# Decoder layer on one core: projection, rotation and split of batches 2 and 3 moved into the attention of the batch in front

## The chip, the cores and the metric

The kernel runs on one core of a Trainium2 chip. The metric is the device time in microseconds of one execution. The engines of the core have queues of their own, each of which runs in order: TensorE (PE, matmuls), VectorE (DVE), ScalarE (ACT), GpSimd (POOL) and SyncE (SP, which here only issues transfers). They wait for one another by semaphores.

## The reference

Input x is 4 batches of 256 tokens of width 256, with a context of width 128. Three sublayers follow, each with a residual and a layer norm:

```python
# 1: differential attention, 32 query heads, 8 key heads, width 8, causal
q1, q2 = split(x @ wq.T); k1, k2 = split(x @ wk.T); v = x @ wv.T
q1, k1, q2, k2 = rope(...)                 # angles of theta 10000
attn = (softmax(q1 k1' * s) - lam_full * softmax(q2 k2' * s)) @ v * (1 - LAMBDA_INIT)
x = layernorm(x + attn @ wo.T)
# 2: x mixed by the attention of the context with itself
energy = (ctx Wq' + bq)(ctx Wk' + bk)'
x = layernorm(x + x @ softmax(energy))
# 3: rmsnorm, attention with 16 query and 4 key heads of width 128 and rope, residual,
#    rmsnorm, mixture of 8 experts of width 512, the best 2 for each token
x = layernorm(x + ffn(x))
```

## The kernel before

Every batch goes through a *front* (sublayers 1 and 2) and a *back* (the attention and the choice of experts of sublayer 3); the experts run at the end over the tokens of all batches. The work is cut into steps, and one list, `ORDER`, holds all of them: `("F", b, step, n)` for a step of batch b's front, `("B", b, step, n)` for the back, and `("M", ...)` for the experts. Each engine walks through this same list and issues what the step holds for it. So the list sets the order on every queue, and a step that is moved in it moves on all engines. `f_` and `k_` write steps of front and back.

The steps of a front that matter here:

- `proj` and `rope`: matmuls of the two tiles of 128 tokens with the 704 columns of the query, key and value weights (L767, in `project1`, both tiles in step `proj`). DVE multiplies by the rotation tables out of PSUM (`rope1_products`, L1254 to L1257) and copies the values (L1259); `proj` holds the products of tile 0, `rope` those of tile 1.
- `split`: fp32 is cut into three bf16 parts. POOL adds the two products (L2002), ACT casts to the high part `hib` (L1754), POOL subtracts (L2004), ACT casts the middle part `midb` (L1759), POOL makes the low part `lob` (L2006). The three POOL instructions stand together in its queue.
- `pack`: the three parts are laid side by side in `qpack` and `kpack`, by DVE (L1268, L1279) in batches 0 (first tile), 2 and 3, by ACT (L1770, L1781) in batch 1 and the second tile of batch 0.
- `kt`, `qt`: TensorE turns the packs with an identity (L791), ACT and DVE copy the result to `KT` and `QT` (L1803, L1808, L1301, L1306).
- `max` 0 to 23: scores with the causal mask (L832, L835) and their row maxima on DVE (L1314). `packmax`, `mx`: each half of the maxima is split and turned (L845) and goes by DMA from SP (L668) into spare rows of `QT`, so that the next scores come out with the maximum subtracted.
- `sTa`, `sTb` for each of 8 groups: transposed scores (L863 to L878), whose exponentials ACT makes (L1793); `pv`: product with the values (L891, L894), copied by DVE to `OT` (L1351); `ot`: turned back (L905) and divided by the sums. Then `at`, `wo`, `x1`, `a2t`, `x1t`, `xm`, `x2` finish sublayers 1 and 2. `x1` and `x2` need a power from POOL (L2013).

In a back, `n1`, `t1`, `v3` and ten steps `p3` make the projections. A `p3` is 8 matmuls for two heads (L987), a swap of halves on ACT (L1860, L1861), a product on DVE (L1477), a product and a sum on POOL (L2025, L2029). `s3`, `e3`, `pt3`, `pv3` are its attention, `wo3` the output projection, `n2` to `scatter` the choice of experts.

PSUM has 8 banks. Most front steps take a pair of banks in turn, (0, 2, 4) at first and only (0, 2) once a back has started; one-bank steps of the front take 6 and 7, the back 4 and 5. `Banks` counts fills and releases: a step waits until the step that held its bank before has been read. Batches 1, 2 and 3 share the buffers of set X, batch 0 uses set Y.

`handover(b, ...)` writes the steps between the attention of batch b and the maxima of batch b + 1, `maxima_beside` the first twelve maxima with steps of the back among them, and `attention13` the exponentials of batch 2 or 3 together with the back attention of batch 0 or 1. `WARM` lists the steps in front of which TensorE runs matmuls of zeros (L751), 42 of them in the first handover.

## Time and profile before

| | |
|---|---|
| runs, us | 842.09, 839.51, 838.9; median 839.51 |
| profiled execution, us | 839.72, of which span 838.0 |
| busy share of the span | PE 87%, DVE 58%, ACT 42%, POOL 33% |
| mean granted clock of TensorE | 0.964 |
| exponentials of batch 1 start | 135.1 us |
| handover to batch 2 | 181.4 to 258.4 us |
| exponentials of batch 2, with the back attention of batch 0 | 258.4 to 334.8 us |
| handover to batch 3 | 334.8 to 422.6 us |

Times in rows are microseconds from the start of the span. "Busy" leaves out waiting. A granted clock of 1.00 is 2.4 GHz, of 0.50 it is 1.2 GHz; values between are a mean of both over a stretch. In a row of instructions in order of time, x8 is how many instructions it merges, and the brackets give how long the engine had been idle before it and what ended that. A row's duration has the tail of the last instruction in it, so the next row often starts before it ends.

### The profile page before, as it was taken

Reading aid. Unit: us, or ns where it says so; the run is one execution under the profiler, and the core shown is the slowest. Engines: PE = TensorE matmul, PEld = TensorE weight load, DVE = VectorE, ACT = ScalarE, POOL = GpSimd, SP = SyncE. Lnnn points to the kernel's source line nnn. Section 1 sums busy time; section 2 is a strip of 40 time slices with the busy share of each in tenths; the row PEclk is TensorE's granted clock in tenths of the full one; section 3 lists DMA queues with packets and bytes.
Section 4 is the critical chain, followed back from the end, with each engine's and each line's share of the span. In section 5 each row is a group of like instructions: output and inputs, shape, how many; then the busy total and the mean of one; then the engine's idle time right before and its main releaser. Section 6 shows DMA issues by size and latency. Waiting matters only on the chain.

```text
span 838.0 us, 12777 instructions
## 1 busy us (share of the span) xinstructions
PE 729.7 (87%) x4663; PEld 485.1 (58%) x4663; DVE 485.7 (58%) x1130; ACT 348.9 (42%) x713; POOL 277.4 (33%) x284
## 2 busy tenths in 40 slices
PE   9779888997887999978779989779889899899995
PEld 4424333344643555865535558668778675788884
DVE  7688665546685644767656353556654345974422
ACT  4375344533414565222345641146564204742221
POOL 2120000007414233503841322346763234543221
PEclk9999999999889999979999999999999999999999
DMA  9940003020000000000000000330004431111104
GB/s 240 229 83 2 9 4 152 23 80 16 11 7 3 2 3 1 13 1 1 27 3 4 1 2 1 117 109 26 1 1 151 173 104 58 50 60 51 39 32 156
DMA packets 31261, 42.86 MB, mean 51 GB/s; under 512 B 3744, under 2 KB 22944, under 8 KB 30944
## 3 DMA queue, kind: packets, MB, share of 16 engines
q1 hardware_dynamic: 28080, 33.51, 13.7%
q0 software_dynamic: 2976, 8.17, 3.1%
q8 instruction: 39, 0.64, 0.3%
q10 hardware_dynamic: 144, 0.36, 0.1%
q14 instruction: 22, 0.18, 0.1%
HBM read 27.00 MB, written 14.63 MB: 50 GB/s over the span
## 4 chain that ended last, share of the span: by engine, by line
PE 59%; DVE 21%; ACT 7%; issue 5%; POOL 4%; DMA 2%; SPq 2%; DVEq 0%; ACTq 0%; POOLq 0%
DVE negmX L1314 6%; PE psK L1160 4%; PE psK L1049 4%; PE psA L891 3%; PE psS L835 2%; PE psS L1192 2%; PE psS L1194 2%; PE psS L1193 2%; PE psK L987 2%; PE psK L1031 2%; PE psS L987 2%; PE psS L832 2%; PE psS L767 2%; PE psS L1049 2%; PE psA L1049 2%
## 5 line engine op out<-in xcount | busy, mean ns | idle before, releaser
L1314 DVE TENSOR_REDUCE negmX<-psS 128x4 f32<-128x1024 f32 (+1 forms) x62 | 74.6, 1220 | 22.5 <-PE psS L835 21.7
L1793 ACT ACTIVATE PTX<-psS 128x1024 f32<-128x1024 f32 x66 | 66.1, 1035 | 27.6 <-PE psS L865 24.6
L2033 POOL TENSOR_TENSOR rc3Y<-sm3Y,neg 128x4 f32<-128x4 f32 x24 | 24.3, 1012 | 132.6 <-ACT P3Y L1873 126.8
L1873 ACT ACTIVATE P3Y<-psK,mx3Y 128x128 f32<-128x128 f32 x96 | 39.1, 420 | 69.8 <-DVE mx3Y L1494 69.8
L2025 POOL TENSOR_TENSOR rbY<-rbY,rope3s 128x512 f32<-128x512 f32 x30 | 38.5, 1282 | 71.5 <-ACT rbY L1861 71.4
L2013 POOL TENSOR_TENSOR rstd<-var,neghalf 128x2 f32<-128x2 f32 x8 | 5.6, 706 | 144.8 <-DVE var L1382 144.6
L2029 POOL TENSOR_TENSOR QK3Y<-raY,rbY 128x512 f32<-128x512 f32 x30 | 40.0, 1333 | 7.3 <-DVE raY L1477 3.3
L987 PE MATMUL psK<-nTY,wq 128*128 128x256 f32 x144 | 37.3, 410 | 4.2 <-DVE raY L1477 4.2
L2055 POOL DMA_INDIRECT xg<-xs_dram,gidx x23 | 27.5, 1196 | 39.9 <-DVE xel L1656 33.1
L835 PE MATMUL psS<-maskb,identb 128*128 128x256 bf16 (+1 forms) x156 | 39.2, 336 | 0.0
L2061 POOL DMA_INDIRECT y_dram<-ysb,yslot x23 | 23.6, 1027 | 41.5 <-ACT ysb L1923 37.2
L1160 PE MATMUL psK<-ew,hT 128*128 x152 | 35.9, 380 | 0.9 <-ACT hT L1916 0.9
L832 PE MATMUL psS<-KTX,QTX 64*128 64x128 bf16 (+1 forms) x332 | 26.1, 261 | 11.6 <-DVE negmX L1314 10.0
L1351 DVE COPY OTX<-psA 128x512 f32<-128x512 f32 x24 | 16.6, 691 | 31.2 <-PE psA L894 31.2
L1666 DVE TENSOR_TENSOR hid<-sil,psS 128x512 f32<-128x512 f32 x19 | 13.1, 687 | 37.0 <-PE psS L1194 36.0
L987 PEld LDWEIGHTS psK<-nTY,wq 128*128 128x128 f32 x144 | 28.7, 206 | 9.4 <-DVE raY L1477 5.3
L1860 ACT COPY rbY<-psK 64x512 f32<-64x512 f32 x22 | 12.8, 582 | 48.9 <-PE psK L987 41.5
L1477 DVE TENSOR_TENSOR raY<-psK,rope3s 128x512 f32<-128x512 f32 x22 | 15.1, 691 | 28.0 <-ACT rbY L1861 28.0
L1049 PE MATMUL psK<-wo,QK3Y 128*128 128x256 f32 x128 | 30.7, 396 | 0.4 <-DVE QK3Y L1499 0.4
L1194 PE MATMUL psS<-ew,xeh 128*128 x76 | 30.1, 396 | 0.0
L832 PEld LDWEIGHTS psS<-KTX,QTX 64*128 64x128 bf16 x332 | 10.1, 99 | 34.2 <-DVE negmX L1314 18.1
L1160 PEld LDWEIGHTS psK<-ew,hT 128*128 128x128 f32 x152 | 27.5, 190 | 4.1 <-issue 1.1
(516 smaller groups left out, 1919.5 us busy)
## 6 DMA issues: line engine op xcount, KB each, us to landing
ew<-in_e SPq DMA_DIRECT2D x24, 512.0 KB, 7.0
xs_dram<-zrow SPq DMA_DIRECT2D x1, 8256.0 KB, 42.4
wq<-in_w3q SPq DMA_DIRECT2D x1, 2048.0 KB, 10.4
wo<-in_w3o SPq DMA_DIRECT2D x1, 2048.0 KB, 8.3
yg<-y_dram SPq DMA_DIRECT2D x8, 256.0 KB, 4.7
...
```

The lines of the kernel that those rows point to most:

```text
L832: mm(o[:, a, j - j0, :], F.QT[half, q_at(s, j), t * P:(t + 1) * P], F.KT[half, s * G1 + (j * 2) // REP1, 0:keys], start=(j == j0), stop=Tr ...
L835: last = mm(o[:, a, :, keys - P:keys], identb[:], maskb[:].unsqueeze(1).broadcast_to([P, pairs, P]), start=False, stop=True, skip_group_ch ...
L987: last = mm(one(banks.of(name))[:, a * T:(a + 1) * T], w[:, k, n * P:(n + 1) * P], bk(b).nT[:, k, :], start=(k == 0), stop=(k == DT - 1))
L1049: last = mm(one(banks.of(name))[:, 0:D], bk(b).QK3[:, G3 + h, t * P:(t + 1) * P], wo3[:, h, :], start=(h == 0), stop=(h == H3 - 1))
L1160: last = mm(o[:, 0:D], hT[:, i % 2, f * P:(f + 1) * P], w[:, 2048 + f * D:2048 + (f + 1) * D], start=(f == 0), stop=(f == FT - 1))
L1194: last = mm(o, xeh[:, i % 2, rows], wl[:, lo + k * F:lo + (k + 1) * F], start=False, stop=(k == DT - 1))
L1314: empty(v.tensor_reduce(fr(b).negm[:, half, t, :, s, j:j + pairs], two(banks.of(name)).rearrange("p (a j k) -> p a j k", a=2, j=pairs), AX ...
L1793: empty(a_.activation(F.PT[:, (3 * g + c) % PTN, :], two(banks.of(name)), ACT.Exp, scale=HD1 ** -0.5), name)
L1873: ins = a_.activation(S.P3[:, i, a, lo:hi], scores[:, lo:hi], ACT.Exp, bias=S.mx3[:, i, 2 * t + k:2 * t + k + 1], accum_out=S.sm3[:, i, 2 ...
L2025: p_.tensor_tensor(S.rb[:, i], S.rb[:, i], rope3s[:, 1, :].unsqueeze(1).broadcast_to([P, 2, T]), ALU.mult)\
L2029: p_.tensor_tensor(S.QK3[:, 2 * n:2 * n + 2, :], S.ra[:, i], S.rb[:, i], ALU.add).then_inc(summed3[b], 1)
L2055: p_.indirect_dma_start(xg[:, i % 4, :], None, xs_dram[:, :], bass.IndirectOffsetOnAxis(ap=gidx[:, i:i + 1], axis=0))\
```

## The change

The functions `handover` and the old `maxima_beside` go. Four things change.

First, `ahead(b, g)` puts the steps `proj`, `rope`, `split` and the new steps `mid` and `packk` of batch b behind group g of the attention of batch b - 1: `attention1(1, ...)` for batch 2, `attention13(2, 0)` for batch 3. For batches 1 to 3 `proj` holds tile 0 alone, on TensorE too, and `rope` tile 1. Step `split` has the high cast on ACT and all three POOL instructions, `mid` the middle cast.

Second, the packing is cut up: `packk` packs the keys (DVE), `pack` the queries, tile 0 on DVE and tile 1 on ACT. A step `pads` clears the unused columns of `qpack` and moves the values from a new buffer `early_values` to `Vx`, once the last `pv` of the batch in front has read it.

Third, what is left of a handover is written out in `whole_order`: the maxima of the first half begin earlier, and `a2t`, `x1t`, `xm`, `x2`, the norms and projections of the backs stand among them.

Fourth, set X gets a layout in which the early buffers don't lie over what the batch in front still uses: one turn of `rt1X`, and `rt2X` inside the accumulator of the last tiles. The entries of `WARM` for `(1, "at")`, `(1, "wo")` and `(2, "kt")` go. In `first_two`, tile 1 of batch 1 is projected four maxima later.

```diff
+def ahead(b, g):
+    return f_(b, *({0: ["proj", ("split", 0)], 1: [("mid", 0)], 3: [("rope", 1), ("split", 1)], 4: [("mid", 1)], 5: [("packk", 0)]} if b == 2 else
+                   {4: ["proj", ("split", 0)], 5: [("mid", 0)], 7: [("rope", 1), ("split", 1), ("packk", 0)], 8: [("mid", 1)]}).get(g, []))
...
-    head1 = {1: ["proj"], 3: [("rope", 1), ("split", 0)], 7: [("split", 1)], 11: [("packmax", 0), ("pack", 0)], 13: [("kt", 0)],
+    head1 = {1: ["proj"], 3: [("split", 0)], 7: [("rope", 1), ("split", 1)], 11: [("packmax", 0), ("pack", 0)], 13: [("kt", 0)],
...
-    order += handover(1, [(0, ("p3", 0)), (0, ("p3", 1)), (0, ("p3", 2)), (0, ("p3", 3)), (0, ("p3", 4)), (0, ("p3", 5)), ()])
-    order += maxima_beside(2, [k_(0, ("p3", n)) for n in range(6, NP3)], [])
+    order += f_(2, "pads", ("kt", 0), ("pack", 0), ("pack", 1)) + f_(1, ("ot", G1 - 1)) + f_(2, ("packk", 1)) + k_(0, ("p3", 0)) + f_(2, ("qt", 0)) + f_(1, "at")
+    order += k_(0, ("p3", 1)) + f_(2, ("kt", 1)) + f_(1, "wo", "x1") + k_(0, ("p3", 2)) + f_(2, ("qt", 1))
...
+    order += k_(1, "n1") + f_(3, "pads", ("kt", 0), ("pack", 0), ("pack", 1)) + k_(0, ("pv3", NC3 - 1)) + k_(1, "n1 scale") + f_(2, ("ot", G1 - 1)) + f_(3, ("packk", 1))
+    order += k_(1, "t1") + k_(0, ("wo3", 0)) + f_(3, ("qt", 0)) + f_(2, "at") + k_(0, ("wo3", 2)) + f_(3, ("kt", 1)) + k_(1, ("p3", 0)) + f_(2, "wo", "x1")
+    order += k_(0, ("wo3", 1)) + f_(3, ("qt", 1))
...
             def rope1_products(b, t):
                 F, name = fr(b), (b, "proj", t)
+                if b and b * TT + t > TT:
+                    dve.wait_ge(low1, b * TT + t)
                 banks.wait_filled(dve, name)
...
+                if b < 2:
+                    empty(v.tensor_copy(F.Vx[:, t, :, 0:HD1], ps[:, 640:704].rearrange("p (g d) -> p g d", d=HD1)), name)
+                else:
+                    empty(v.tensor_copy(early_values[:, t, :], ps[:, 640:704]), name)
...
+            def pads(b):
+                F = fr(b)
+                banks.wait_filled(dve, (b - 1, "pv", G1 - 1))
+                v.memset(F.qpack[:, :, :, 48:SLOT], 0.0).then_inc(late_pads, 1)
+                v.tensor_copy(F.Vx[:, :, :, 0:HD1], early_values[:].rearrange("p t (g d) -> p t g d", d=HD1))
```

TensorE at the end of the attention of batch 1, before (OTX is the output to be turned, nTY the normalised rows for the heads, warmb the zeros):

```order
L972 MATMUL psK<-wv,nTY 128x512 x2
L905 MATMUL psA<-ident,OTX 128x128 x4
L767 MATMUL psS<-wqkv,xTsX 128x512 x2
L767 MATMUL psS<-wqkv,xTsX 128x192 x2
L767 MATMUL psS<-wqkv,xTsX 128x512 x2
L767 MATMUL psS<-wqkv,xTsX 128x192 x2
L987 MATMUL psK<-nTY,wk 128x256 x4
L905 MATMUL psA<-ident,OTX 128x128 x4
L987 MATMUL psK<-nTY,wk 128x256 x4
L751 MATMUL psA<-warmb 128x512 x6
L914 MATMUL psA<-ident,att1X 128x128 x4
```

The same place in the changed kernel, up to the first maximum of batch 2 (L845):

```order
L918 MATMUL psA<-ident,OTX 128x128 x4
L804 MATMUL psS<-identb,kpackX 128x128 x16
L918 MATMUL psA<-ident,OTX 128x128 x4
L1002 MATMUL psK<-nTY,wk 128x256 x4
L804 MATMUL psS<-identb,qpackX 128x128 x32
L927 MATMUL psA<-ident,att1X 128x128 x4
L1002 MATMUL psK<-nTY,wk 128x256 x4
L804 MATMUL psS<-identb,kpackX 128x128 x16
L937 MATMUL psA<-wo,tTX 128x256 x4
L1002 MATMUL psK<-nTY,wq 128x256 x4
L804 MATMUL psS<-identb,qpackX 128x128 x32
L845 MATMUL psS<-KTX,QTX 128x128 x8
```

The projection (L767) and the zeros are gone from here, and the turn of the packed keys stands where the projection stood.

ACT at groups 0 to 2 of the exponentials of batch 1, before (PTX is what the exponentials write, mrowX the maxima of the second half):

```order
L1793 ACTIVATE PTX<-psS 128x1024
L1793 ACTIVATE PTX<-psK 128x1024
L1793 ACTIVATE PTX<-psS 128x1024
L1798 COPY tTY<-psA 128x512
L1793 ACTIVATE PTX<-psS 128x1024
L1793 ACTIVATE PTX<-psK 128x1024
L1793 ACTIVATE PTX<-psS 128x1024
L1814 COPY mrowX<-psS 96x256
```

and after:

```order
L1837 ACTIVATE PTX<-psS 128x1024
L1837 ACTIVATE PTX<-psK 128x1024
L1837 ACTIVATE PTX<-psS 128x1024
L1842 COPY tTY<-psA 128x512
L1795 CAST hibX<-rt1X 128x640
L1837 ACTIVATE PTX<-psK 128x1024
L1837 ACTIVATE PTX<-psS 128x1024 x2
L1858 COPY mrowX<-psK 96x256
L1800 CAST midbX<-rt1X 128x640
```

The high cast of batch 2's first tile stands ahead of the exponentials of group 1, the middle cast behind them.

POOL at the same stage, before (rstd is the power of a layer norm of batch 0, rstdb that of the back):

```order
L2006 TENSOR_TENSOR lobX<-rt1X,midbX 128x640
L2013 TENSOR_TENSOR rstd<-var,neghalf 128x2 x2
L2022 TENSOR_TENSOR rstdb<-varb,neghalf 128x2
L2025 TENSOR_TENSOR rbY<-rbY,rope3s 128x512
L2029 TENSOR_TENSOR QK3Y<-raY,rbY 128x512
```

and after:

```order
L2052 TENSOR_TENSOR lobX<-rt1X,midbX 128x640
L2048 TENSOR_TENSOR rt1X<-rt1X,acc 128x640
L2050 TENSOR_TENSOR rt1X<-rt1X,hibX 128x640
L2052 TENSOR_TENSOR lobX<-rt1X,midbX 128x640
L2059 TENSOR_TENSOR rstd<-var,neghalf 128x2
L2048 TENSOR_TENSOR rt1X<-rt1X,acc 128x640
L2050 TENSOR_TENSOR rt1X<-rt1X,hibX 128x640
L2052 TENSOR_TENSOR lobX<-rt1X,midbX 128x640
L2059 TENSOR_TENSOR rstd<-var,neghalf 128x2
L2068 TENSOR_TENSOR rstdb<-varb,neghalf 128x2
```

Each power of batch 0's layer norms now stands behind a whole block of three.

## Rows read from the trace of the kernel before

**Rows 1.** Windows by stage: length, busy us of each engine, granted clock, DMA

```profile
131.00:181.40 50.40, 45.72 (x330) 19.40 (x323) 24.47 (x87) 26.06 (x30) 2.12 (x3) 0.97 0.27 96
181.40:230.20 48.80, 39.65 (x242) 27.88 (x242) 30.61 (x78) 17.59 (x23) 25.89 (x20) 0.93 0.04 12
230.20:258.40 28.20, 21.65 (x140) 11.86 (x140) 19.98 (x26) 6.02 (x13) 9.55 (x9) 0.88 0.03 8
258.40:334.80 76.40, 70.67 (x546) 38.60 (x547) 40.16 (x83) 42.90 (x104) 21.71 (x25) 0.98 0.01 2
334.80:375.90 41.10, 36.40 (x234) 29.97 (x232) 26.88 (x82) 10.73 (x11) 12.26 (x9) 0.90 0.03 7
375.90:422.60 46.70, 36.56 (x201) 23.48 (x201) 31.12 (x58) 14.15 (x27) 28.91 (x25) 0.94 0.04 13
```

**Rows 2.** TensorE in order of time, first handover: start, length, instruction, idle before

```profile
200.25 3.19 PE L751 MATMUL psS<-warmb 128*128 128x512 bf16 x14
...
212.25 1.09 PE L914 MATMUL psA<-ident,x1X 128*128 128x128 f32 x4 [4.08 <-DVE x1X L1387]
...
216.55 3.72 PE L751 MATMUL psS<-warmb 128*128 128x512 bf16 x14
...
238.36 0.61 PE L832 MATMUL psS<-KTX,QTX 64*128 64x256 bf16 x4 [2.50 <-DVE negmX L1314]
...
258.37 0.44 PE L863 MATMUL psS<-QTX,KTX 64*128 64x512 bf16 x2 [1.12 <-DMA QTX<-mrowX]
```

**Rows 3.** Chain that ended last, in order of time: start, us, what

```profile
46.67 2.41 ACT qpackX L1770 x2
...
181.59 4.74 PE psS L767 x16
...
390.19 1.73 PE psK L987 x8
```

**Rows 4.** DVE in order of time: rotation, pads, packing, copy to KT

```profile
184.00 0.82 DVE L1254 TENSOR_TENSOR rt1X<-psS,rope1s 128x640 f32<-128x640 f32 x1 [1.25 <-PE psS L767]
...
185.54 0.21 DVE L1259 COPY VxX<-psS 128x64 f32<-128x64 f32 x1
...
198.60 0.48 DVE L1265 MEMSET qpackX<- 128x512 uint32 x1
...
199.60 1.48 DVE L1268 COPY qpackX<-midbX 128x1024 bf16<-128x1024 bf16 x1
...
212.03 1.21 DVE L1301 COPY KTX<-psS 128x2048 bf16<-128x2048 bf16 x1
...
216.11 0.39 DVE L1279 COPY kpackX<-hibX 128x128 bf16<-128x128 bf16 x3
...
357.32 0.42 DVE L1268 COPY qpackX<-midbX 128x1024 bf16<-128x1024 bf16 x1
```

**Rows 5.** POOL in order of time: power, split, a normalisation

```profile
163.19 0.70 POOL L2013 TENSOR_TENSOR rstd<-var,neghalf 128x2 f32<-128x2 f32 x1 [15.53 <-DVE var L1382]
...
191.98 1.60 POOL L2002 TENSOR_TENSOR rt1X<-rt1X,rt2X 128x640 f32<-128x640 f32 x1
194.41 1.40 POOL L2004 TENSOR_TENSOR rt1X<-rt1X,hibX 128x640 f32<-128x640 f32 x1 [0.83 <-ACT hibX L1754]
...
313.00 1.01 POOL L2033 TENSOR_TENSOR rc3Y<-sm3Y,neg 128x4 f32<-128x4 f32 x1 [5.47 <-ACT P3Y L1873]
```

**Rows 6.** ACT in order of time: swap, high cast, an exponential of the back

```profile
188.09 0.58 ACT L1860 COPY rbY<-psK 64x512 f32<-64x512 f32 x1 [6.31 <-PE psK L987]
...
193.60 0.72 ACT L1754 CAST hibX<-rt1X 128x640 bf16<-128x640 f32 x1 [4.34 <-POOL rt1X L2002]
...
311.14 0.37 ACT L1873 ACTIVATE P3Y<-psK,mx3Y 128x128 f32<-128x128 f32 x1 [2.94 <-DVE mx3Y L1494]
```

**Rows 7.** The page's costliest group: count, busy us, mean ns, idle before and releaser

```profile
L1314 DVE TENSOR_REDUCE negmX<-psS 128x4 f32<-128x1024 f32 (+1 forms) x62 | 74.6, 1220 | 22.5 <-PE psS L835 21.7
```

**Rows 8.** POOL in order of time, split of batch 1's first tile

```profile
38.66 1.40 POOL L2004 TENSOR_TENSOR rt1X<-rt1X,hibX 128x640 f32<-128x640 f32 x1 [3.35 <-ACT hibX L1754]
```

161 lines of the change are left out of this document (91 added, 70 removed).

## The prediction

> **What bounds the kernel now.** I began with the windows of each engine [rows 1], cut where the program changes stage. The reader is to see two kinds of stretch. In 131 to 181.4 us (exponentials of batch 1), in 258.4 to 334.8 and in the one after 422.6, TensorE is busy for 45.7 of 50.4 us and 70.7 of 76.4: matmuls bound them. Between them lie the two handovers to the next batch, 181.4 to 258.4 us and 334.8 to 422.6 us. There TensorE is busy 39.65 + 21.65 = 61.3 of 77.0 us and 36.4 + 36.56 = 73.0 of 87.8 us, and the clock granted to it is below 1: 0.93 and 0.88 in the first, 0.90 and 0.94 in the second. The first batch-2 maximum is the cut at 230.2. TensorE's instructions in order of time show what it waits for [rows 2]: 4.08 us for x1, 2.50 us for a maximum, 1.12 us for the DMA of the maxima; and two rows of 14 warm-up matmuls, 3.19 and 3.72 us long, that multiply zeros into a bank nobody reads. So a handover is a chain: projection, rotation on DVE, split between POOL and ACT, packing, turning, copy to KT and QT, twelve maxima, their DMA, exponentials.
>
> What a perfect handover would save follows from these rows. First: 15.7 us of waits, 42 warm-up matmuls (28 at the 0.22 us of the row at 200.25, and the last 14 in 3.7 us, about 9.8 us), and 0.07 x 48.8 + 0.12 x 28.2 = 6.8 us lost to the clock, together 32.3 us. Second: 14.8 us of waits and 0.10 x 41.1 + 0.06 x 46.7 = 6.9 us of clock, 21.7 us. The projections are no saving: 4.74 us a batch, two tiles of 2.37 us [rows 3], are paid where they go.
>
> **Step 1, the exponentials of batch 1 get longer.** Two tiles of projection: +4.7 us in a stretch that TensorE bounds. Beside them stand new instructions in queues that run in order. (a) Each tile holds a pair of banks until DVE has read it: 1.75 us from the start of the first product to the end of the values' copy [rows 4]; the third scores matmul behind it takes that pair, and comes only 1.3 us later, so it waits 0.6 us twice. (b) On ACT the cast to hib now stands ahead of three exponentials, and it waits for POOL's sum. ACT is late by about 3 us there; three pairs of banks and ACT's slack (26.1 busy of 50.4 us [rows 1]) cover that. (c) POOL runs sum, difference and low part as one block (1.5, 1.4 and 1.4 us [rows 5]), and the middle cast between the last two comes after the exponentials of that group. The norm's power (0.70 us [rows 5]) of batch 0 stands behind the block on POOL, DVE waits for it, and behind that wait stand the copy of the values to OT and with it TensorE's turn of OT. Counted through from 135.1 us, the turn after `wo` is 1.2 us later against its predecessor than now, the one after `xm` 1.0 us. Sum of the step: 4.7 + 1.2 + 1.2 + 1.0, less 0.6 of waits that exist now, **+7.5 us**.
>
> **Step 2, the first handover gets shorter.** Let T be the end of the turn of OT 6, which is 181.4 now. DVE clears the pads (2 x 0.48 us), moves the values, copies K into KT (1.21) and packs half of the queries (1.2 us when nothing disturbs it; its second copy takes 0.42 alone and 1.48 beside POOL's work) [rows 4]. By T+5 both are done, since rotation and split are long over. ACT packs the other half (2.41 us for two copies [rows 3], and 0.6 for the third by its size, 3.1 us) from T+2.1 to T+5.3. TensorE meanwhile turns K, turns OT 7 and makes one pair of heads (1.73 us [rows 3]), and waits some 1.7 us. Then query turns, `at`, heads, second K turn, `wo`, heads, query turns: all ready when their turn comes, until it waits 2.1 us for the last copy to QT. The first maximum starts at T+17.2 instead of T+48.8.
>
> From there to the exponentials it takes longer than now, since a2t, x1t, xm and seven pairs of heads are woven in: 27 us of matmuls, about 22.5 us of DVE up to the last maximum (twelve at 1.15 us; the group's mean is 1.22 with its tail [rows 7]). DVE takes its work in order, and the rotation product of a pair of heads waits for ACT's swap (2 x 0.58 us [rows 6]), so maxima wait that are already there. Counted through, the last maximum ends at T+45.8, the pack of the maxima 1.2 us later, and from there to the first exponential scores it is 5.9 us (ACT's swap and evacuation, then the DMA that the scores at 258.37 wait for now [rows 2]). Together 35.7 us against 28.2 now. With the warm-ups gone and gaps of 2.1 and 3.9 us left, I add 3 us of slow clock: the stretch with the wait of 2.50 us ahead of 238.36 [rows 2] is granted 0.88 now [rows 1], which is 3.4 us. So the handover is 17.2 + 35.7 + 3 = 55.9 us instead of 77.0: **-21.1 us**.
>
> **Step 3, the second handover.** In the exponentials of batch 2 one tile goes ahead of group 5 (+2.4 us). There are only two pairs of banks there, so the second scores matmul waits for the rotation: +1.25 us. ACT's cast waits for POOL's sum, but ACT idles 2.94 us ahead of a normalised exponential [rows 6]; POOL's block pushes its own normalisation (now at 313.00 [rows 5]) back by 3.6 us, and the turn that needs it comes 5 us after it. Both are covered. Sum +3.6 us. The second tile goes ahead of group 8 (+2.4 us). Then DVE becomes late: rotation 1.75, keys packed in 1.2 us (twelve copies, three of them in 0.39 [rows 4]) or up to 2.7 beside POOL's sum, three copies, norm of the back, pads, copy of K, pack, copy, norm scale. TensorE stands in front of the turn of the normalised rows (t1) for about 5.5 us, ahead of 14 us of output projection that it could do now. Counted through from 329.8 us, the first maximum comes at 365.6 + 3.6 = 369.2 instead of 375.9, -6.7 us. From there to the exponentials of batch 3: 39 us of matmuls against 33 now, since output projection, xm, t2 and logits come later; with DVE at 32 us and the same in-order waits I get 48.9 instead of 46.7 us, and 2 us of slow clock after the long wait. Sum of the step: -6.7 + 2.2 + 2.0 = **-2.5 us**.
>
> **Step 4, the start.** The second tile of batch 1's projection moves behind four maxima. Now POOL's chain sets the pace there: the difference at 38.66 waits for ACT's cast [rows 8], and low part and second sum follow. The difference comes 1.2 us earlier, but the second sum, that could start near 42.3 now, waits for a rotation that ends near 42.7: **+0.5 us**.
>
> Parts that cost nothing: the transfers of the next x, which wait for the projection's banks, are issued earlier than now and are small; the move of buffers of set X and of the products to the accumulator's tail adds no wait in the order, since those tiles are written later. The first maximum of batch 3's successor does not exist, so the last 415 us stay.
>
> **The sum**, against the profiled execution's 839.72 us: +7.5 - 21.1 - 2.5 + 0.5 = -15.6, so **824 us**. The median of the runs shown is 839.51, 0.2 us from that execution.
>
> What I have not seen, bounded from both sides: the clock without warm-ups is worth between 0 and 6.8 us in the first handover (what it loses now) if it stays as it is, and, at worst, all its matmuls at 1.2 GHz (below; 61.3 us busy less 9.8 of warm-ups, 6.8 of slow clock and the 4.7 of the projection moved leave 40.0; adding up its matmuls one by one I had 40.6, which I take). The in-order waits of DVE among the maxima cost between 0 (matmuls alone bound: 27 and 39 us instead of 35.7 and 48.9) and what I counted plus again as much. The wait at t1 is between 0 and 7 us.
>
> **A rule that speaks against the change.** The rows: 14 warm-ups take 3.19 us at 200.25 and 3.72 at 216.55, behind the wait of 4.08 us [rows 2]; the first are at 2.4 GHz, some of the second at 1.2. The Trainium skill (TensorE: Matmul & The Clock Gate, section "What's actually happening") says the same the other way round: the throttled state is the default, and activity releases it. By that rule the 42 removed warm-ups are a loss wherever real work does not take their place; the trace agrees that a long wait is followed by slow matmuls.
>
> **Rivals.**
> 1. *The handovers fall to their matmuls.* For it: DVE is busy 58 of 87.8 us in the second and 50.6 of 77.0 in the first, so no other engine is full, and the swap may be quicker than my count. Half of the waits left in the first (55.9 - 40.6 = 15.3 us) and the second (21.7 - 2.5 = 19.2 us) don't arise: 824 - 7.7 - 9.6 = 807 us. Against it: DVE's queue is in order.
> 2. *No gain.* The chain was not late, only moved: the casts and POOL's block hold the exponentials (four casts of 0.72 us [rows 6] behind 1.75 us of rotation and 1.55 of sum, four middle casts of 0.72), 4 x (1.75 + 1.55 + 0.72) = 16 us that I cover with banks, less 3 that the count already holds: +13 us, 837 us. For it: two pairs of banks only in batch 2. Against it: ACT's share of 0.52 to 0.56 in both stretches.
> 3. *Slower, by the clock.* Without warm-ups TensorE falls to 1.2 GHz early in each handover and never leaves it, since waits of about 2 us recur. In the first, 40.6 us of matmuls at half speed are 81 us and outlast every wait: 81 + 7.5 against 77.0, +11.5 instead of -13.6. That alone gives 849 us. It decides from 16 us of extra slow time, that is from 32 us spent at the low clock. For it: the granted clock of 0.88 to 0.94 in both handovers now, warm-ups and all [rows 1]. Against it: my gaps are fewer than now.
>
> **Chances.** Forecast (816 to 832) 0.45; rival 1 0.23; rival 2 0.15; rival 3 0.11; the rest, 0.06, falls between. The range 805 to 839 leaves out about 0.1 at either end. A change of 0.5% (4.2 us) is about what a measurement of this kernel can tell. Faster: forecast, rival 1, a quarter of rival 2 and part of the rest, 0.75; no change 0.13; slower 0.12.
>
> **What would show it.** In the changed profile: exponentials of batch 1 from first scores to the turn of OT 6 53.8 us instead of 46.3; the first maximum of batch 2 17 us after that turn; waits for x1 gone from the list of the first handover; a wait of 4 us or more at t1 in the second, and the two handovers (first exponential scores) 13.6 and then another 2.5 us earlier than now. I am wrong if the clock in the handovers is below 0.85, if exponentials wait on hib for more than 2 us of TensorE's time, or if the maxima run at TensorE's own pace.

## The result, and the profile after

| | before | after |
|---|---|---|
| median of the runs, us | 841.14 (838.90 to 842.66, 6 runs) | 829.17 (826.09 to 830.91, 6 runs) |
| profiled execution, us | 839.72 | 830.91 |
| its span, us, and mean granted clock | 838.0, 0.964 | 829.2, 0.961 |

The ratio is 0.9846, with a 95% interval of 0.9816 to 0.9877: the changed kernel is 1.5% faster, 12 us by the medians. The forecast was 824 us, range 805 to 839. The two profiles stand only 8.8 us apart, since the profiled execution of after is the slowest of its six; why is read below.

Windows of after, with the columns of [rows 1]. The cuts are the first exponential scores of batch 1, the turn of the keys of batch 2, the first maximum of batch 2, its first exponential scores, the two tiles of projection of batch 3, the first maximum of batch 3 and its first exponential scores.

```profile
138.06:190.74 52.68, 47.32 (x328) 20.72 (x328) 26.96 (x94) 28.07 (x34) 10.82 (x9) 1.00 0.20 69
190.74:208.74 18.00, 13.53 (x139) 12.06 (x136) 15.10 (x42) 12.85 (x14) 8.43 (x7) 0.99 0.06 16
208.74:246.40 37.66, 30.89 (x183) 20.92 (x184) 24.56 (x38) 10.68 (x21) 18.21 (x16) 0.91 0.02 6
246.40:292.02 45.62, 41.02 (x333) 21.59 (x333) 27.85 (x48) 25.46 (x62) 11.07 (x14) 1.00 0.01 2
292.02:320.18 28.16, 26.51 (x190) 15.43 (x189) 11.79 (x32) 17.02 (x42) 12.16 (x13) 1.00 0.01 2
320.18:357.34 37.16, 30.50 (x225) 25.32 (x224) 22.72 (x73) 13.57 (x16) 10.99 (x10) 0.95 0.02 7
357.34:410.02 52.68, 42.53 (x236) 28.85 (x237) 34.12 (x71) 14.17 (x27) 24.74 (x21) 0.93 0.04 12
```

The exponentials of batch 1 take 52.7 us (46.3 before), the first handover 18.00 + 37.66 = 55.7 instead of 77.0, at a granted clock of 0.99 and 0.91 instead of 0.93 and 0.88. So from the first exponential scores of batch 1 to those of batch 2 it is 108.3 us instead of 123.2: -14.9. From there to the exponentials of batch 3 it is 163.6 instead of 164.3 us: -0.6. Inside these the first maximum of batch 3 comes 110.9 us behind the scores of batch 2 instead of 117.5, and the stretch from it to the exponentials of batch 3 takes 52.7 us instead of 46.7. What being ahead won there, 6.6 us, the work put among the maxima took back.

TensorE of after in order of time, what is left of waits (compare [rows 2]):

```profile
155.37 0.66 PE L918 MATMUL psA<-ident,OTX 128*128 128x128 f32 x4 [1.77 <-DVE OTX L1384]
...
174.73 0.66 PE L918 MATMUL psA<-ident,OTX 128*128 128x128 f32 x4 [1.07 <-DVE on L1394]
...
195.49 1.95 PE L804 MATMUL psS<-identb,qpackX 128*128 128x128 bf16 x32 [1.52 <-DVE qpackX L1299]
...
208.74 0.61 PE L845 MATMUL psS<-KTX,QTX 64*128 64x128 bf16 x8 [2.94 <-DVE QTX L1339]
...
237.05 0.39 PE L845 MATMUL psS<-KTX,QTX 64*128 64x256 bf16 x4 [2.02 <-DVE negmX L1347]
...
330.66 0.55 PE L1034 MATMUL psK<-ident,P3Y 128*128 128x128 f32 x3 [4.29 <-DVE QK3Y L1538]
...
336.51 0.63 PE L927 MATMUL psK<-ident,xnbY 128*128 128x128 f32 x4 [0.96 <-DVE xnbY L1498]
```

The 4.08 us for x1 and both rows of 14 warm-ups are gone. In the second handover a wait of 4.29 us is new. It does not stand at the turn of the normalised rows (336.51), where the prediction put one, but 5.9 us earlier: the second half of the last turn of P3 needs a bank that DVE must first copy out. What DVE does meanwhile, and POOL beside it:

```profile
324.49 1.74 DVE L1291 COPY kpackX<-hibX 128x128 bf16<-128x128 bf16 x3
...
326.96 1.42 DVE L1291 COPY kpackX<-lobX 128x128 bf16<-128x128 bf16 x1
...
329.92 0.68 DVE L1538 COPY QK3Y<-psK 128x512 f32<-128x512 f32 x1
```

```profile
324.52 1.55 POOL L2048 TENSOR_TENSOR rt1X<-rt1X,acc 128x640 f32<-128x640 f32 x1 [1.98 <-DVE acc L1274]
326.91 1.42 POOL L2050 TENSOR_TENSOR rt1X<-rt1X,hibX 128x640 f32<-128x640 f32 x1 [0.84 <-ACT hibX L1795]
```

Twelve key copies stand ahead of the copy that empties the bank, and behind them the copy to OT and the last steps of a turned output. Three of the key copies take 1.74 us beside POOL's sum and a single one 1.42 us beside its difference; three such copies took 0.39 us alone [rows 4]. The Trainium skill (SBUF — State Buffer, section "Who interferes with whom") says that DVE and POOL hold one pair of ports by turns and for a whole instruction; the rows agree, since the copies end within 0.2 us of POOL's instruction (326.23 against 326.07, 328.38 against 328.33).

**The 3.8 us that came back.** At the exponentials of batch 3 after leads by 12.6 us (410.02 against 422.62), at the end by 8.8. The program is the same in between. The loss lies almost wholly in one place, ahead of the first gathered rows. The stretch from the last warm-ups to these, before and then after:

```profile
659.60:682.36 22.76, 18.66 (x96) 14.65 (x94) 9.84 (x49) 2.14 (x3) 8.67 (x9) 0.93 0.71 248
```

```profile
647.23:673.50 26.27, 22.73 (x93) 17.87 (x93) 9.77 (x49) 2.24 (x3) 8.87 (x9) 0.74 0.64 221
```

The same matmuls stand 3.5 us apart, at a granted clock of 0.93 and 0.74. In the twelve profiles of the experiments this stretch took 22.7 to 23.1 us five times, 25.5 to 26.5 six times, and 21.5 once, where 8 warm-ups had been added. The same is seen in the exponentials of batch 0, whose instructions no kernel here changes. Before, after, and one experiment:

```profile
70.49:135.13 64.64, 53.18 (x458) 20.00 (x458) 45.90 (x87) 25.60 (x31) 0.00 (x0) 0.97 0.10 34
```

```profile
71.77:138.06 66.29, 54.84 (x457) 20.17 (x457) 45.86 (x87) 25.61 (x31) 0.00 (x0) 0.95 0.10 34
```

```profile
71.23:134.42 63.19, 51.74 (x458) 19.78 (x458) 45.88 (x87) 25.61 (x31) 0.00 (x0) 1.00 0.10 34
```

Over all 14 profiles this stretch takes one of three times, near 63.2, 64.7 or 66.2 us, with a clock of 1.00, 0.97 or 0.95; its waits of TensorE add up to 11.3 us each time. So two profiles can differ by 3 us in the one stretch and by up to 4 in the other without any cause in the program that the rows show. That is why the two profiles show 8.8 us and the medians 12.0: what the parts of the change are worth is read from a stretch and its clock, and what the whole is worth from the runs. In the 23 runs of before that went with the first experiments the time falls as the mean granted clock rises (correlation -0.91, about 5 us for 0.01 of clock).

### The profile page after: what moved, and what is told of

Its sections match the earlier page's. It is cut to its first block, busy times and chain, and to the rows that moved or that the text cites. A ratio compares the mean times of both kernels' runs of the same rounds, so it can differ in the third digit from the quotient of the medians.

```text
span 829.2 us, 12712 instructions
## 1 busy us (share of the span) xinstructions
PE 721.2 (87%) x4618; PEld 483.2 (58%) x4621; DVE 479.8 (58%) x1124; ACT 353.6 (43%) x719; POOL 276.8 (33%) x284
## 3 DMA queue, kind: packets, MB, share of 16 engines
q1 hardware_dynamic: 28080, 33.51, 13.7%
## 4 chain that ended last, share of the span: by engine, by line
PE 60%; DVE 24%; ACT 7%; issue 5%; DMA 2%; SPq 1%; POOL 1%; DVEq 0%; ACTq 0%
DVE negmX L1347 6%; PE psK L1175 4%; PE psK L1064 3%; PE psA L904 3%; PE psK L1002 2%; PE psS L780 2%; PE psS L1207 2%; PE psS L1064 2%; PE psS L1209 2%; PE psS L1208 2%; PE psS L848 2%; PE psK L1046 2%; PE psS L1002 2%; PE psS L804 2%; PE psA L1064 2%
## 5 line engine op out<-in xcount | busy, mean ns | idle before, releaser
L1347 DVE TENSOR_REDUCE negmX<-psS 128x4 f32<-128x1024 f32 (+1 forms) x62 | 74.5, 1219 | 23.6 <-PE psS L848 23.1
L1919 ACT ACTIVATE P3Y<-psK,mx3Y 128x128 f32<-128x128 f32 x96 | 39.1, 420 | 67.7 <-DVE mx3Y L1533 67.7
L2071 POOL TENSOR_TENSOR rbY<-rbY,rope3s 128x512 f32<-128x512 f32 x30 | 38.7, 1289 | 86.8 <-ACT rbY L1907 86.6
L2048 POOL TENSOR_TENSOR rt1X<-rt1X,acc 128x640 f32<-128x640 f32 x6 | 9.2, 1541 | 141.7 <-DVE acc L1274 141.7
L845 PE MATMUL psS<-KTX,QTX 64*128 64x128 bf16 (+1 forms) x332 | 25.2, 253 | 20.0 <-DVE negmX L1347 14.2
L845 PEld LDWEIGHTS psS<-KTX,QTX 64*128 64x128 bf16 x332 | 9.8, 96 | 40.1 <-DVE negmX L1347 21.2
L1906 ACT COPY rbY<-psK 64x512 f32<-64x512 f32 x22 | 12.8, 582 | 39.2 <-PE psK L1002 39.1
L1018 PE MATMUL psK<-QK3Y 128*128 128x256 f32 x96 | 29.1, 386 | 0.0
## 6 DMA issues: line engine op xcount, KB each, us to landing
wq<-in_w3q SPq DMA_DIRECT2D x1, 2048.0 KB, 10.2
```

The costliest lines, as they stand in the source:

```text
L845: mm(o[:, a, j - j0, :], F.QT[half, q_at(s, j), t * P:(t + 1) * P], F.KT[half, s * G1 + (j * 2) // REP1, 0:keys], start=(j == j0), stop=Tr ...
L1018: mm(o[a][:, P:384], q[:, P:T], k[:, :], start=False, stop=True, skip_group_check=True)
L1347: empty(v.tensor_reduce(fr(b).negm[:, half, t, :, s, j:j + pairs], two(banks.of(name)).rearrange("p (a j k) -> p a j k", a=2, j=pairs), AX ...
L1919: ins = a_.activation(S.P3[:, i, a, lo:hi], scores[:, lo:hi], ACT.Exp, bias=S.mx3[:, i, 2 * t + k:2 * t + k + 1], accum_out=S.sm3[:, i, 2 ...
L2071: p_.tensor_tensor(S.rb[:, i], S.rb[:, i], rope3s[:, 1, :].unsqueeze(1).broadcast_to([P, 2, T]), ALU.mult)\
```

## The experiments

All ratios are to the kernel before, run on the same chip at the same time; after has 0.9846. "Stretch 1" is from the first exponential scores of batch 1 to those of batch 2, "stretch 2" from there to those of batch 3, both in us from one profile. In the edits shown, long lines are cut, and `...` stands for what is left out.

| kernel | median, us | ratio, 95% interval | stretch 1 | stretch 2 |
|---|---|---|---|---|
| before | 841.1 | 1 | 123.2 | 164.3 |
| after | 829.2 | 0.9846, 0.9816 to 0.9877 | 108.3 | 163.6 |
| e1 batch 3 late | 837.3 | 0.9946, 0.9922 to 0.9971 | 110.0 | 173.8 |
| e5 batch 2 late | 836.3 | 0.9926, 0.9896 to 0.9955 | 118.8 | 166.2 |
| e2 packing late | 830.9 | 0.9859, 0.9830 to 0.9889 | 109.8 | 163.7 |
| e3 42 warm-ups back | 841.0 | 0.9973, 0.9948 to 0.9997 | 118.3 | 165.3 |
| e4 before without them | 841.3 | 0.9976, 0.9946 to 1.0006 | 121.8 | 165.9 |
| e6 old second handover | 829.6 | 0.9853, 0.9812 to 0.9893 | 110.2 | 166.5 |
| e7 choice later | 827.1 | 0.9822, 0.9782 to 0.9862 | 108.4 | 160.5 |
| e9 warm-ups at the scores | 829.1 | 0.9839, 0.9793 to 0.9885 | 110.6 | 163.7 |
| e10 routing later | 823.8 | 0.9770, 0.9739 to 0.9801 | 108.3 | 157.0 |
| e11 e7, warm-ups in the tail | 828.4 | 0.9828, 0.9796 to 0.9860 | 108.4 | 160.5 |
| e12 e7, ahead two groups later | 831.8 | 0.9861, 0.9829 to 0.9894 | 111.4 | 164.1 |
| e13 e6 with e10's edit | 822.7 | 0.9763, 0.9723 to 0.9802 | 110.2 | 156.8 |

**e1: only batch 2 ahead, in the new order.**

```diff
-                   {4: ["proj", ("split", 0)], 5: [("mid", 0)], 7: [("rope", 1), ("split", 1), ("packk", 0)], 8: [("mid", 1)]}).get(g, []))
+                   {}).get(g, []))
...
+    order += f_(3, "proj", ("split", 0)) + k_(0, ("pv3", NC3 - 1)) + f_(2, ("ot", G1 - 1)) + f_(3, ("mid", 0), ("rope", 1), ("split", 1), ("packk", 0), ("mid", 1))
+    order += k_(1, "n1") + f_(3, "pads", ("kt", 0), ("pack", 0), ("pack", 1)) + k_(1, "n1 scale") + f_(3, ("packk", 1))
```

> Projection, rotation, split and key packing of batch 3 go back behind the exponentials of batch 2; all else as after. Theory 1 (the chain projection to packing is hidden by being ahead): the exponentials of batch 2 lose 5.0 us of projection, the 1.27 us bank wait and the 4.29 us wait ahead of the second turn of P3, but a chain of about 2.5 + 1.75 + 1.5 + 0.7 + 1.4 + 0.7 + 1.4 us for the first tile and 7.5 us for the second stands open again with 3 us of matmuls beside it, so the first maximum of batch 3 comes about 17 - 3 - 6 = 8 us later: 835 to 839 us. Theory 2 (being ahead is worth nothing in the second handover, since it measured -0.6 us; the waits only change places): within 2 us of the kernel after, 827 to 831 us.

Measured: 837.3 us, as theory 1 had it, with stretch 2 10.2 us longer. Its chain from projection to packing lies open on TensorE:

```profile
337.24 1.86 PE L805 MATMUL psS<-identb,kpackX 128*128 128x128 bf16 x16 [9.43 <-DVE kpackX L1292]
...
342.17 1.08 PE L928 MATMUL psK<-ident,xnbY 128*128 128x128 f32 x4 [3.06 <-DVE xnbY L1499]
```

Read alone this says that being ahead is worth 10 us in the second handover, while after gains 0.6 there over before. The two do not go together; e6 decides.

**e5: only batch 3 ahead.** The same edit on batch 2; its four steps stand in the handover again, and the move of the values waits until tile 1 has been read.

```diff
-    return f_(b, *({0: ["proj", ("split", 0)], 1: [("mid", 0)], 3: [("rope", 1), ("split", 1)], 4: [("mid", 1)], 5: [("packk", 0)]} if b == 2 else
+    return f_(b, *({} if b == 2 else
...
+    order += f_(2, "proj", ("split", 0)) + f_(1, ("ot", G1 - 1)) + f_(2, ("mid", 0), ("rope", 1), ("split", 1), ("packk", 0), ("mid", 1))
```

> The same for batch 2: its projection, rotation, split and key packing go behind the exponentials of batch 1. Theory 1: the exponentials of batch 1 shrink by 6.4 us (52.7 to 46.3), the first maximum of batch 2 moves from 18.0 us behind the turn of OT 6 to about 32 us: net +8 us, 837 us. Theory 2 (the gain of the first handover comes from what is woven among the maxima, and from the missing warm-ups): within 2 us of 829.

Measured: 836.3 us. The three parts of stretch 1, columns as in [rows 1]:

```profile
137.40:183.90 46.50, 44.10 (x315) 18.78 (x315) 21.61 (x79) 26.15 (x30) 2.12 (x3) 1.00 0.20 70
183.90:217.10 33.20, 19.55 (x150) 16.42 (x150) 21.68 (x57) 15.40 (x17) 17.31 (x13) 0.79 0.06 17
217.10:256.20 39.10, 31.10 (x184) 20.96 (x184) 25.30 (x38) 10.67 (x21) 18.35 (x16) 0.90 0.02 5
```

The exponentials are back at 46.5 us, and the first maximum comes 33.2 us behind them instead of 18.0, both as theory 1 counted (46.3 and 32). The clock of the middle part is 0.79: TensorE is busy for 19.6 of 33.2 us.

But e5 is still 0.7% faster than before (0.9926), with nothing of batch 2 ahead; batch 3 is ahead in it, for which e6 below shows no gain. Its three parts of 46.5, 33.2 and 39.1 us stand against 46.3, 48.8 and 28.2 before: the new order of the handover alone, without its warm-ups, brings the first maximum 15.6 us nearer and gives 10.9 back among the maxima. Being ahead then brings it another 15.2 us nearer and lengthens the exponentials by 6.2. By the ratios, 0.9926 and 0.9846, about half of the 13 us goes with being ahead in this order and about half stands without it. What being ahead would be worth in the old order of the first handover was not run.

**e2: key packing later.**

```diff
-   ... 7: [("rope", 1), ("split", 1), ("packk", 0)], 8: [("mid", 1)]}).get(g, []))
+   ... 7: [("rope", 1), ("split", 1)], 8: [("mid", 1), ("packk", 0)]}).get(g, []))
```

> The first key packing of batch 3 stands behind the last turn of P3 in the list and not ahead of it. Theory 1 (the 4.29 us in front of the second half of that turn is DVE's copy of pv3 6 queued behind twelve key copies beside POOL's work): that wait falls to under 1 us; about half comes back as a wait for the keys or at the normalised rows, so 826 to 827.5 us against 829. Theory 2 (the packing sits on the chain to the first maximum): the wait moves, the first maximum is as late as now, 829 plus or minus 0.7.

Measured: 830.9 us, stretch 2 163.7 us: no gain, theory 2. TensorE of e2 in order of time, P3's turn and the turn of the keys:

```profile
325.11 0.55 PE L1034 MATMUL psK<-ident,P3Y 128*128 128x128 f32 x3 [1.04 <-DVE QK3Y L1538]
...
328.57 1.36 PE L804 MATMUL psS<-identb,kpackX 128*128 128x128 bf16 x16 [2.91 <-DVE kpackX L1291]
```

The 4.29 us became 1.04 us at P3's turn and 2.91 us ahead of the turn of the keys. That turn starts 84.4 us behind the scores of batch 2 here and 84.6 us in after, and the first maximum 110.7 us and 110.9. The wait changed its place and not its length: TensorE waits here for DVE's packing of the keys, and moving the packing behind P3's turn did not shorten that. A long wait shows where TensorE stood, not what would be won at that place.

**e3 and e4: the 42 warm-ups, put into after and taken out of before.**

```diff
-WARM = {(0, "proj", 0): 11, (0, "kt", 0): 36, (0, "kt", 1): 6, 
+WARM = {(0, "proj", 0): 11, (0, "kt", 0): 36, (0, "kt", 1): 6, (1, "at", 0): 6, (1, "wo", 0): 8, (2, "kt", 0): 14, (2, "kt", 1): 14,
```

> The 42 removed warm-up matmuls stand again at the same names (6 ahead of at and 8 ahead of wo of batch 1, 14 ahead of each key turn of batch 2). Theory 1 (in the new order these places have no long wait, so the warm-ups are work on the path): 42 times 0.22 us is 9 us, less 2 us that fall into waits and up to 3.5 us of slow clock that goes away: 832 to 836 us. Theory 2 (the clock theory: what the removed warm-ups gave back is worth as much as they cost): 829 or below, with the granted clock of the first handover at 0.98 or above.

Measured: 841.0 us, 1.3% or 10.7 us more than after, beyond what theory 1 had (3 to 7). TensorE of e3 in order of time (39 of the 42 are recorded):

```profile
188.77 2.97 PE L764 MATMUL psS<-warmb 128*128 128x512 bf16 x13
...
197.04 1.24 PE L764 MATMUL psA<-warmb 128*128 128x512 bf16 x5
...
200.29 3.19 PE L764 MATMUL psS<-warmb 128*128 128x512 bf16 x14
...
204.20 1.89 PE L764 MATMUL psA<-warmb 128*128 128x512 bf16 x7
```

They add 9.3 us where nothing waits but for 1.5 us, and stretch 1 grows by 9.9 us in the profile. The clock gives nothing back: 0.97, 0.99 and 0.92 in the three parts of stretch 1, 1.00, 0.99 and 0.91 in after. The forecast range took 3.5 us of clock off that never came; why the median grew by somewhat more than the 9.3 us stays open.

> The kernel before, without the 42 warm-up matmuls around the first handover and with nothing else changed. Theory 1 (they are mostly work on the path, as in the kernel after, where putting them back made the stretch from the exponentials of batch 1 to those of batch 2 9.9 us longer in the profile): that stretch falls from 123.2 to about 117 us, since 4 us of their time hides in waits for x1 and the keys: 0.993 times the kernel before. Theory 2 (the clock theory of rival 3: they pay in the old order, where waits are longer): 1.0 to 1.008 times, with the granted clock of the handover under 0.88.

Measured: 841.3 us, 0.9976 with an interval that holds 1. Neither theory met it. In the old order the warm-ups cost next to nothing. The first handover of e4, up to the first maximum:

```profile
181.90:229.90 48.00, 32.77 (x199) 25.82 (x197) 31.95 (x78) 17.68 (x23) 26.11 (x20) 0.89 0.04 12
```

Its waits for the keys, TensorE in order of time:

```profile
205.54 1.87 PE L791 MATMUL psS<-identb,kpackX 128*128 128x128 bf16 x16 [4.55 <-DVE kpackX L1279]
...
218.21 1.58 PE L791 MATMUL psS<-identb,kpackX 128*128 128x128 bf16 x16 [4.01 <-DVE kpackX L1279]
```

It is 48.0 us instead of 48.8. TensorE is busy for 6.9 us less than in [rows 1], and the time is found again as waits, the two for the keys above all, with a clock of 0.89 for 0.93. So the removal of warm-ups alone gains next to nothing in the old order; in the new order, leaving them in loses most of the gain.

**e6: batch 2 ahead, the second handover as before.** The handover and the maxima of batch 3 stand in the order of before, made of the new, smaller steps.

```diff
-    order += k_(1, "n1") + f_(3, "pads", ("kt", 0), ("pack", 0), ("pack", 1)) + k_(0, ("pv3", NC3 - 1)) + ...
+    order += f_(3, "proj") + k_(0, ("pv3", NC3 - 1)) + f_(2, ("ot", G1 - 1)) + f_(3, ("split", 0), ("mid", 0), ("rope", 1)) + k_(0, ("wo3", 0)) + f_(2, "at")
+    order += f_(3, ("split", 1), ("packk", 0), ("mid", 1), "pads", ("pack", 0)) + k_(0, ("wo3", 1)) + f_(2, "wo", "x1") + f_(3, ("kt", 0), ("packk", 1)) + ...
```

> Batch 2 as in the kernel after; the second handover in the order of before (projection of batch 3 behind the exponentials of batch 2, four parts of the output projection, norm and logits of batch 0 ahead of its maxima, little woven among the maxima), with today's steps. Theory 1 (in the second handover being ahead gains about 10 us, and the new weaving of back work among the maxima gives 6 us and more of it back, so the half of the change on batch 3 is worth nothing): from the exponentials of batch 2 to those of batch 3 164 us as before, and 0.984 to 0.987 times the kernel before, like the kernel after. Theory 2 (the second half is worth what was forecast, 2.5 us, or more, and clock luck hid it): 0.988 to 0.992 times.

Measured: 829.6 us, a ratio of 0.9853, with after within 0.1% of it: theory 1. From the scores of batch 2 to the first maximum of batch 3, and from there to its exponentials:

```profile
247.01:366.83 119.82, 106.41 (x779) 67.82 (x780) 67.50 (x164) 56.56 (x118) 32.57 (x34) 0.97 0.01 4
366.83:413.50 46.67, 37.15 (x202) 23.84 (x202) 30.86 (x56) 14.15 (x27) 28.55 (x24) 0.93 0.04 13
```

In after these take 110.9 and 52.7 us: being ahead brings the first maximum 8.9 us nearer, and the maxima take 6.0 us longer. Stretch 2 of this one profile is 2.9 us longer than in after, and its next stretch, up to the last warm-ups, 1.9 us shorter (235.3 against 237.2), so that 1.0 us is left. So the half of the change that concerns batch 3 shows no gain in the runs; their intervals, of 0.3 to 0.4% on either side, would hide some 3 us. The 8 us that e1 lost (0.9946 against 0.9846) are then mostly not the worth of being ahead but the loss of an order that was written for it and is run without it. In the old order four parts of output projection, 3.62 us each, stand between the projection and the second turn of the keys; TensorE waits 0.37 us at the first turn of the keys in e6 and 9.43 us in e1.

**e7: choice of experts later.** The step of the maxima of batch 3 in which DVE and POOL choose, rank and scatter for batch 0 goes into the exponentials of batch 3.

```diff
-   ... k_(0, "choose") + k_(1, ("p3", 7)), k_(0, "rank", "slots", "scatter") + k_(1, ("p3", 8)), ...
+   ... k_(1, ("p3", 7)), k_(1, ("p3", 8)), ...
+        order += k_(0, "choose") if b == 3 and g == 4 else []
+        order += k_(0, "rank", "slots", "scatter") if b == 3 and g == 5 else []
```

> The choice of experts, rank, slots and scatter of batch 0 stand in the exponentials of batch 3, behind groups 4 and 5, and not among its maxima. Theory 1 (DVE's in-order queue sets the pace of the maxima of batch 3, 34.1 of 52.7 us busy with waits for raY, cntb and total on TensorE's side): the stretch from the first maximum to the exponentials falls from 52.7 to about 50 us, the exponentials grow by less than 1: 0.982 times the kernel before, 2 us less than the kernel after. Theory 2 (the waits only change names, since the maxima and the woven projections alone fill it): within 0.7 us of the kernel after.

Measured: 827.1 us. The stretch from the first maximum of batch 3 to the exponentials:

```profile
355.29:404.90 49.61, 41.42 (x234) 28.57 (x235) 31.20 (x53) 14.16 (x27) 24.46 (x20) 0.96 0.01 2
```

It takes 49.6 us for 52.7, with DVE busy for 2.9 us less and TensorE for 1.1. That is theory 1 in the profile; by the runs it is not told apart from after, since the two intervals overlap.

**e9: five warm-ups ahead of the first exponential scores of batches 2 and 3.**

```diff
-   (2, "t2", 0): 12,
+   (2, "t2", 0): 12, (2, "exp", 0, 0): 5, (3, "exp", 0, 0): 5,
```

> The kernel after with five warm-up matmuls ahead of the first exponential scores of batches 2 and 3, where TensorE waits 1.2 us for the DMA of the maxima. Theory 1 (the slow matmuls behind these waits come from the waits, and five matmuls that fit into the wait keep the clock up): 1 to 3 us less than the kernel after, 0.981 to 0.984 times the kernel before. Theory 2 (the clock goes down for what lay before, 2 us and more of waits among the last maxima, and five matmuls are too few or too late): the same as the kernel after or 0.5 us more.

Measured: 829.1 us, no difference to after: theory 2. In its profile the 10 us behind the scores of batch 3 are granted 1.00, where after has 0.66, but e10, which has none of these warm-ups, has 1.00 there too; up to the last warm-ups it then takes 237.3 us, after 237.2.

**e10: norm, logits and choice of batch 0 later.** e7's edit, and the steps n2, n2 scale, t2 and lg too.

```diff
+   order += k_(0, *{1: ["n2"], 2: ["n2 scale"], 3: ["t2"], 4: ["lg"], 5: ["choose"], 6: ["rank", "slots", "scatter"]}.get(g, [])) if b == 3 else []
```

> As e7, and the second norm of batch 0, its turn, logits and choice also stand in the exponentials of batch 3 (behind groups 1 to 6). Theory 1 (DVE's in-order queue, not TensorE's matmuls, sets the pace of the maxima of batch 3): the stretch from the first maximum to the exponentials, 52.7 us in the kernel after and 49.6 with only the choice moved, falls to 46 to 48 us; the exponentials grow by 2 us of matmuls and some waits: 0.978 to 0.982 times the kernel before. Theory 2 (what is left is the chain max, pack, DMA and the projections; or the steps moved hold the exponentials up by waiting there): 0.982 to 0.986 times, with the stretch after the start of the exponentials 3 us or more longer than 237.2.

Measured: 823.8 us, 5.4 us below after by the medians, and the intervals do not overlap. The maxima of batch 3:

```profile
355.25:401.35 46.10, 39.09 (x222) 27.23 (x222) 26.72 (x39) 14.16 (x27) 22.63 (x19) 0.96 0.01 2
```

The stretch takes 52.7, 49.6 and 46.1 us in after, e7 and here, with DVE busy for 34.1, 31.2 and 26.7 us and TensorE for 42.5, 41.4 and 39.1: the time is as theory 1 had it. Of the 6.6 us, 3.4 are work that left TensorE too and 3.1 are waits that went; e7, where TensorE lost only 1.1 of 3.1 us, is the clearer case for DVE. The part behind the start of the exponentials grew by 3.0 us (240.2 for 237.2 up to the last warm-ups), which is the length that theory 2 named, and did not eat the gain.

**e11: e7 with more warm-ups in the tail.**

```diff
-   (2, "t2", 0): 12,
+   (2, "t2", 0): 15, (2, "lg", 0): 5,
```

> As e7, with 15 instead of 12 warm-up matmuls ahead of the turned second norm of batch 2 and 5 ahead of its logits, each beside a wait of about 1 us. Theory 1 (the stretch from the warm-ups to the first gathered turn took 22.8 us in half of the profiles and 25.5 to 26.3 in the others because the clock fell inside these waits): it takes 22.8 to 23.5 us, the median falls by 1 to 2 us against e7: 0.980 to 0.981 times the kernel before. Theory 2 (the clock falls for the whole of what happens there, and the extra matmuls are paid): 0.982 to 0.984 times, stretch 23 to 27 us.

Measured: 828.4 us, not better than e7's 827.1. The profile has the stretch at 21.5 us with a clock of 1.00, but it is the profile of the fastest of seven runs (821.2; the other six took 827.3 to 829.8). Theory 1 is left open: one profile can't tell how often the clock stays up. The median gained nothing.

**e12: e7 with the steps of batch 2 two groups later.**

```diff
-   {0: ["proj", ("split", 0)], 1: [("mid", 0)], 3: [("rope", 1), ("split", 1)], 4: [("mid", 1)], 5: [("packk", 0)]}
+   {2: ["proj", ("split", 0)], 3: [("mid", 0)], 5: [("rope", 1), ("split", 1)], 6: [("mid", 1)], 7: [("packk", 0)]}
```

> As e7, with the steps of batch 2 ahead two groups later in the exponentials of batch 1 (groups 2, 3, 5, 6, 7). Theory 1 (the turns behind wo and xm wait 1.77 and 1.07 us because POOL's norm power stands behind its block of sum, difference and low part, and the two bank waits of 0.62 us are where a tile of projection stands): the turn behind wo waits 0.8 us as in the kernel before, one late turn stays, the bank waits stay, so the exponentials of batch 1 take 51 to 51.7 us instead of 52.7, and the first maximum stays 18 us behind: about 1 us less than e7. Theory 2 (the keys come too late for the first turn): 1 to 3 us more behind the turn of OT 6, e7 plus 1 us.

Measured: 831.8 us, about 3 us worse than e7 by the ratios, whose intervals overlap; both theories missed. The turn behind `wo` waits less and the place of the second tile became worse:

```profile
151.53 0.66 PE L920 MATMUL psA<-ident,OTX 128*128 128x128 f32 x4 [0.84 <-DVE OTX L1386]
...
176.06 0.39 PE L878 MATMUL psS<-QTX,KTX 64*128 64x512 bf16 x2 [2.26 <-DVE early_values L1281]
...
179.22 0.61 PE L890 MATMUL psS<-QTX,KTX 64*128 64x256 bf16 x4 [2.45 <-ACT PTX L1839]
```

The first wait is 0.84 us in place of 1.77, as expected, but scores wait 2.26 us for the bank with the second tile, and 2.45 for an exponential. The exponentials of batch 1 take 57.2 us, and the first maximum stands 18.0 us behind them, as in after.

**e13: the old second handover with e10's edit.** It differs from e10 in the second half of the change alone. The edit against e6:

```diff
-   + k_(0, "n2", "n2 scale")
-   order += f_(3, ("qt", 1)) + k_(0, "t2", "lg")
+   order += f_(3, ("qt", 1))
+   order += k_(0, *{1: ["n2"], ..., 6: ["rank", "slots", "scatter"]}.get(g, [])) if b == 3 else []
```

> The old second handover (batch 3 not ahead, as in e6) with second norm, turn, logits and choice of batch 0 moved into the exponentials of batch 3 (as in e10): it differs from e10 in the second half of the change alone. Theory 1 (with DVE relieved among the maxima, being ahead shows its worth, since nothing of batch 0 covers the chain from projection to packing any more): from the exponentials of batch 2 to those of batch 3 160 to 163 us against 156.8 in e10, 0.980 to 0.984 times the kernel before against e10's 0.977. Theory 2 (the second half of the change is worth nothing in any order): within 1.5 us of e10, 0.976 to 0.979 times.

Measured: 822.7 us, e10 within 0.1%, stretch 2 156.8 against 157.0 us. That is theory 2: with DVE relieved too, the second half of the change shows no gain. It is also the fastest median of all kernels here, 2.4% below before, with e10 beside it and not told apart from it.

## Why the prediction was right, and where it was not

- **Step 1**, exponentials of batch 1, +7.5 us forecast: 52.7 us for 46.3, +6.4. The bank waits are 0.62 us twice (0.6 forecast), and the turn behind `wo` waits 1.77 us, the one behind `xm` 1.07. The reason given for the turns, POOL's power behind its low part, is in the rows, and with it a thing the step did not count: DVE's variance takes 1.13 us beside POOL's low part.

```profile
151.20 1.13 DVE L1415 TENSOR_SCALAR var<-mv 128x2 f32<-128x2 f32 x1
```

```profile
150.90 1.40 POOL L2052 TENSOR_TENSOR lobX<-rt1X,midbX 128x640 bf16<-128x640 f32 x1 [2.22 <-ACT midbX L1800]
152.41 0.73 POOL L2059 TENSOR_TENSOR rstd<-var,neghalf 128x2 f32<-128x2 f32 x1
```

  The 1.1 us that did not come are luck of the clock. It was 1.00 in this stretch of after, where it was 0.96 before, and the step had left it as it was. Of nine profiles with this stretch and its end unchanged four, with after, took 52.7 us at 1.00 and the other five 54.1 to 54.3 us at 0.97. Against 46.3 us at 0.96 the latter are +7.8 to +8.0, so the step was a little too small, not too large.
- **Step 2**, the first handover, 55.9 us forecast: 55.7. First maximum 18.0 us behind the turn (17.2), waits of 1.52 and 2.94 us on the way (1.7 and 2.1), then 37.7 to the exponentials (38.7 with the slow clock). e5 shows the path up to the first maximum as counted, and also that half of the step's gain stands without being ahead: the forecast did not part the two. This step carries the gain; e6, which has it and the second handover in the old order, has 0.9853. Taking the warm-ups out gains next to nothing alone (e4), but the new order loses most of the gain with them (e3).
- **Step 3**, the second handover, -2.5 us forecast: -0.6 in the profile, and no gain in e6 and e13. Here the prediction failed. Its way to the first maximum was right in the sum: 110.9 us behind the scores of batch 2, 6.6 us nearer than before (6.7 forecast), with +3.6 us from group 5 on and a bank wait of 1.27 as counted. The term that was too small is the stretch from the first maximum to the exponentials, forecast 2.2 + 2.0 = 4.2 us longer and measured 6.0. Counted as the prediction counts, the waits are 10.2 us (9.9 forecast), the matmuls 42.5 less 0.07 x 52.7 of slow clock, 38.8 (39), and the slow clock 3.7 us where 2.0 stood. The wait at t1, 5.5 us, was put at the wrong place: it stood as 4.29 us ahead of P3's turn, since key copies ran beside POOL for 1.74 and 1.42 us and the copy that frees the bank was behind them. What the step did not see is that the work of batch 0 among the maxima could be moved out, with or without being ahead: e10 took 6.6 us there out of 52.7 and paid 3.0 behind it.
- **Step 4**, the start, +0.5 us: the exponentials of batch 0 start at 71.8 us instead of 70.5 in the two profiles. Nine of the other eleven profiles with the new start have 71.1 to 71.7, the other two 72.1, and e4 with the old start 71.0. So the step is worth 0.1 to 1.1 us against e4 and 0.6 to 1.6 against the one profile of before: the forecast is inside, and one pair of profiles can't size it.
- **The sum.** -15.6 us forecast, -12.0 by the medians, -13.0 by the ratio. The term "the last 415 us stay" held for the program and not for its clock: 3.5 us were lost behind the last warm-ups in the profile shown, 1.7 in the exponentials of batch 0. Steps 1 and 2 were forecast at -13.6 together; the profile of after has -14.9, the others of the same order -12.6 to -14.9, at a clock of 0.95 in the slower ones and 0.97 in the faster. Step 3 forecast 1.9 us that did not come, which leaves -13.7 us, near the ratio's -13.0; the rest is within the spread of the runs.
- **Rivals.** *The handovers fall to their matmuls*: no, 37.7 us for 27 and 52.7 for 39; e7 and e10 show that in the second a part of the difference was DVE's queue. *No gain*: no, the exponentials wait 0.62 us twice and 1.27 once. *Slower by the clock*: no, the handovers stand at 0.99, 0.91, 0.95 and 0.93, none below 0.85. The rule weighed there, the Trainium skill (TensorE: Matmul & The Clock Gate, section "What's actually happening"), that rest is the throttled state and activity releases it, would have made the 42 warm-ups a loss to be without. The rows say otherwise for this kernel: with real matmuls closer together the clock rose from 0.93 to 0.99 up to the first maximum, and putting them back cost 10.7 us (e3). The rule itself is not contradicted: e5, which leaves TensorE idle for 13.7 of 33.2 us, is granted 0.79.

Not settled: what being ahead is worth in the first handover apart from the new order, since no run has batch 2 ahead in the old order; and how often each clock level comes in the stretch behind the last warm-ups, and whether e11's warm-ups change that. The runs give a mean clock for the whole, not for the stretch.
